# More filler matmuls per step up to step 30 of a recurrent start-up

**Profiler page.** One profiled execution on the slowest core, in us unless ns is written; L12 is line 12 of the kernel. 1 busy time (PEld: TensorE's weight loads), 2 busy tenths in 40 slices (PEclk: granted clock), 3 DMA queues, 4 the chain that ended last, 5 costly groups with the idle time before them and its releaser, 6 DMA issues.

```text
span 589.7 us, 20148 instructions
## 1 busy us (share of the span) xinstructions
PE 525.5 (89%) x7315; PEld 483.4 (82%) x7356; DVE 424.1 (72%) x2402; ACT 352.9 (60%) x1297; POOL 33.6 (6%) x85
## 2 busy tenths in 40 slices
PE   7967887889789898989999989898999998889998
PEld 3736675888679898989888989898989988879998
DVE  4447678767776887878787878787879788664432
ACT  2235345775256676757676767676676767565562
POOL 6000000000000000000000000000000000000000
PEclk9679659699759999999999999999999999999999
DMA  8810101010100101010101010101101010100000
GB/s 204 327 15 6 20 1 20 3 13 10 16 11 6 16 5 17 12 20 3 19 12 17 7 15 16 12 10 12 16 14 13 4 17 13 18 1 3 11 7 10
DMA packets 75118, 14.32 MB, mean 24 GB/s; under 512 B 71411, under 2 KB 74111, under 8 KB 74638
## 3 DMA queue, kind: packets, MB, share of 16 engines
q1 hardware_dynamic: 74566, 11.96, 11.2%
q10 hardware_dynamic: 456, 1.08, 0.6%
HBM read 7.78 MB, written 1.05 MB: 15 GB/s over the span
## 4 chain that ended last, share of the span: by engine, by line
PE 68%; DVE 17%; issue 6%; ACT 6%; DMA 1%; SPq 1%; POOL 0%; DVEq 0%; ACTq 0%; POOLq 0%
PE pH L488 16%; PE pG L488 12%; PE pV L488 12%; PE pY L488 9%; PE pL L488 8%; PE pC L578 5%; PE pS L488 5%; ACT hid L864 2%; PE pC L488 2%; DVE latNlo L976 2%; DVE acc L1073 1%; DVE gB L1137 1%; DVE ghi L1140 1%; DVE glo L1143 1%; ACT gC L879 1%
## 5 line engine op out<-in xcount | busy, mean ns | idle before, releaser
L864 ACT ACTIVATE hid<-pH,b 128x256 f32<-128x256 f32 (+1 forms) x320 | 116.3, 433 | 3.9 <-PE pH L488 3.9
L488 PE MATMUL pY<-w,hid 128*128 128x128 f32 x608 | 85.1, 284 | 0.0
L488 PE MATMUL pH<-ghi,w1hi 128*128 128x256 f16 (+1 forms) x320 | 76.7, 254 | 9.1 <-ACT hid L864 7.3
L488 PE MATMUL pH<-ghi,w1lo 128*128 128x256 f16 (+1 forms) x320 | 77.0, 255 | 0.0
L488 PE MATMUL pH<-glo,w1hi 128*128 128x256 f16 (+1 forms) x320 | 76.9, 255 | 0.0
L488 PEld LDWEIGHTS pY<-w,hid 128*128 128x128 f32 x608 | 74.6, 193 | 0.2
L871 ACT ACTIVATE gT<-pG 128x32 f32<-128x32 f32 x128 | 24.7, 193 | 70.5 <-PE pG L488 70.3
L488 PE MATMUL pV<-w,hid 128*128 128x128 f32 x416 | 58.2, 283 | 0.0
L1124 DVE SCALAR_TENSOR_TENSOR gRZ<-gT,g 128x32 f32<-128x32 f32 x128 | 24.5, 191 | 46.6 <-ACT gT L871 46.0
L1137 DVE TENSOR_TENSOR gB<-gRZ,gC 128x16 f32<-128x16 f32 x128 | 22.5, 175 | 46.9 <-ACT gC L879 44.5
L879 ACT ACTIVATE gC<-pG 128x16 f32<-128x16 f32 x128 | 23.5, 183 | 52.9 <-PE pG L488 52.8
(11 more groups left out here) (177 smaller groups left out, 1569.6 us busy)
## 6 DMA issues: line engine op xcount, KB each, us to landing
w<-in_w SPq DMA_DIRECT2D x2, 2048.0 KB, 13.1
qbd<-qh SPq DMA_DIRECT2D x256, 16.0 KB, 1.9
out<-acc SPq DMA_DIRECT2D x16, 64.0 KB, 1.5
xT<-in_xT ACTq DMA_DIRECT2D x1, 960.0 KB, 8.2
hid<-in_WqT SPq DMA_DIRECT2D x1, 512.0 KB, 5.6
hid<-in_Wout SPq DMA_DIRECT2D x1, 512.0 KB, 10.3
lWh<-in_lWh SPq DMA_DIRECT2D x1, 256.0 KB, 2.8
lWx<-in_lWx SPq DMA_DIRECT2D x1, 256.0 KB, 3.1
```

The costliest lines, as they stand in the source:

```text
L488: return nc.tensor.matmul(o, lhsT=lhsT, rhs=rhs, start=start, stop=stop, skip_group_check=True)
L864: A(hid[:, e % NHID, c, 0:W], pH[half][:, W * at:W * (at + 1)], ACT.Gelu, bias=b1[:, e, c:c + 1], scale=1.0 / SP).then_inc(gelu, 1)
```

**Old kernel.**

| what | value |
|---|---|
| median of 3 runs | 589.59 us (589.52 to 589.71) |
| the profiled execution, its own time | 591.56 us |
| its span in the trace | 589.7 us |
| mean granted clock of TensorE | 0.93 |
| TensorE busy (matmul) | 525.5 us, 89% |
| TensorE weight loads | 483.4 us, 82% |
| VectorE busy | 424.1 us, 72% |
| ScalarE busy | 352.9 us, 60% |
| share of TensorE in the chain that ended last | 68% |

**Computes.**

```python
def step(carry, xw_t):                       # LSTM
    prev_h, prev_c = carry
    a = xw_t + prev_h @ Wh
    i, f, o = (jax.nn.sigmoid(a[:, n*H:(n+1)*H]) for n in range(3))
    g = jnp.tanh(a[:, 3*H:])
    next_c = f * prev_c + i * g
    next_h = o * jnp.tanh(next_c)
...
x = x + attention(LSTM(x))                   # causal, 16 heads of 64, latent of 32
...
def step(h, inp):                            # GRU
    x_t, prop = inp
    comb = jnp.concatenate([x_t, h], axis=-1)
    z = jax.nn.sigmoid(comb @ Wz + bz)
    r = jax.nn.sigmoid(comb @ Wr + br)
    h_cand = jnp.tanh(jnp.concatenate([x_t, r * h], axis=-1) @ Wh + bh)
    h_new = (1.0 - z) * h + z * h_cand
    h_next = jnp.where(prop, jnp.tanh(h_new @ Wp + bp), h_new)   # prop at every 4th step
...
x = x + experts(GRU(x))                      # top 2 of 8, hidden 512
```

**Modification.** Three edits. `startup_fill` gives 2 in every step that isn't a fold, where it gave 1 in steps 12 to 15 and from 18 on (it stands at the end of every step below 30, and once more at the end of steps below 18). A new group of that size comes behind the LSTM's products in steps 0 to 17. And the group ahead of the GRU's candidate, in the steps 18 to 29 that have no values product, has 4 fillers for 2.

```diff
 def startup_fill(k):
-    return 0 if k in FOLDS else 1 if unit_at(k, O_T) is not None or k >= LAG else 2
+    return 0 if k in FOLDS else 2
...
                 if t < LAG:
                     l_step(t)
+                    keep_warm(k, startup_fill(k))
                 if unit_at(k, O_T) is not None:
                     turn_probs(unit_at(k, O_T))
                 if unit_at(k, O_V) is not None:
                     values(unit_at(k, O_V), k)
                 elif LAG <= k < WARM_END:
-                    keep_warm(k, 2)
+                    keep_warm(k, 4)
```

**Effect.** The edit hardly moved the run time (-0.47%).

Over 20 runs each the changed kernel took 588.55 us (585.38 to 593.19) and the kernel before 591.0 us (589.52 to 595.16). The ratio is 0.9953, 95% interval 0.9934 to 0.9972. (The 589.59 us at the head of the document are the median of the first three runs of the kernel before; the 20 spread more.) Both kernels scatter by several microseconds from one execution to the next, so one trace of each says where, and the sets of runs say how much.

The account below looks back on a forecast made before the run. Up to step 30 a serial chain of recurrence steps, set partly by three engines and partly by TensorE and its clock, was taken to bound the kernel. 589.6 + 4 - 5.3 gave 588.3 us, range 582.5 to 594.5 us.

Parts of the forecast that it names:

- The cost: Steps 1 to 29: new fillers mostly free early, 3 us in steps 11 to 17, perhaps 1 us in 18 to 29; together 4 us.
- The gain: Time won where TensorE's clock stays at full: 3 us from 71.30 to 92.12 us, 2 us at 105; up to 5.3 us.
- hardly anything: Window 38:46 us, at clock 0.50 before: next to no time was expected to be won there.
- The drop at 105 us: Behind the stretch where the old fillers end: if the clock's fall to half there doesn't come, 2 us more won.
- the 3 us: Five steps from 71.30 to 92.12 us, mostly at half clock: 3 us won if the clock stays up there.
- The rival: Clock still falls where it did, as waits before can't be filled; fillers cost double, 594 us; chance of slower 0.38.

**Why the prediction was right, and where its terms were off.**

**What decided it.** The 62 new fillers kept TensorE's clock up: of 82 us at half clock they took 30 away, and the kernel got 2.7 us of 591 shorter by the means (ratio 0.9953, 0.9934 to 0.9972). That the clock is the carrier is shown by a kernel with all 62 in place but 64 columns wide for 512: 77.8 us at half, ratio 1.0 (0.9982 to 1.0017). How the 2.7 us come about is an estimate: at 0.27 us for each microsecond at half, the slope over 150 runs of seven kernels, the 30 us are worth 8.2 us, and what is left, 5.5 us, is the price of the fillers in TensorE's stream. With the ends of the slope's interval, 0.24 and 0.30, they are 7.3 and 4.6, or 9.1 and 6.4.

**Direction and time.** Forecast: 588.3 us, faster, by two large terms that nearly cancel. Measured: 588.55 us. Part of that closeness is luck: the forecast started from 589.59 us, the median of three runs, and over 20 runs the kernel before takes 591.0. Of the change itself 1.3 us were forecast, and 2.5 came by the medians. By the estimate both terms were too small. The sum also took its gain of "up to 5.3 us" in full, though 5 of it hung on two conditions, that the clock stays up from 71 to 92 us and that it doesn't drop at 105; the second failed, and the first held, for the most part, in one of two traces. Gains that stood in no term took their place.

**The cost, forecast 4 us.** Estimated at 5.5 us from the runs. The place was right: steps 15 and 16, at the full clock in both kernels, took 6.24 us together for 5.43. The reading that two more fillers ahead of the GRU's candidate fit in the wait for gRZ, the gates that VectorE hands over, was made at one step, 19, and holds there: with only that group enlarged 0.30 us of wait are left behind four fillers, at the full clock. It doesn't hold in steps 18 and 26, where the candidate's product started 0.24 and 0.25 us after gRZ was done, for 0.06 and 0.05 before. The 5.5 us are 0.09 us a filler of the 0.21 that one holds the engine, so by this estimate rather more than half of their time vanishes in waits.

**The gain, forecast up to 5.3 us.** This is the term that was most mis-sized: the estimate from the runs is 8.2. The forecast gave it 3 us for the steps from 71 to 92 us, 2 us for a drop of the clock at 105 us that wouldn't come, and "hardly anything" in 38 to 46.
- The drop at 105 us came all the same: the clock in 102:106 was 0.56 and in 106:110 0.59 in the changed kernel's first trace. The 2 us for it were wrong.
- 42:46 went from 0.50 to 1.00, and the step that fills the GRU's first block, step 18, shrank from 7.74 to 6.22 us, as the clock stayed up through the wait for x1 (58:62: 1.00 for 0.77). The forecast had no term for it, and named waits that can't be filled only as the way to a slower kernel. With the group behind the LSTM's products alone, step 18 took 6.12 us and its gate activation started as early (62.85 us), and the kernel took 589.75 us, ratio 0.9975. But the trace of the kernel with 64 columns has this gain too (6.13 us) and no gain in the whole, so how much of it is due to the fillers is open.
- Steps 21 to 25, the stretch from 71 to 92 us before, took 18.40 us for 20.82 in that trace, near the 3 us. In a second, slower execution the clock was down again in 78:82 (0.50) and the same five steps took 21.31 us. The kernel with 64 columns had 19.71 us there in its trace. So this gain comes in some executions and not in others.
- The sixteen products that multiply the attention's weights together in step 5 took 1.97 us for 3.13 in the first trace, as the clock fell later, and 3.08 in the second. The forecast had no term for this either.
- Behind 122 us, where no filler stands, 28 us at half became 21 and 25 in the two traces of the changed kernel. That part wasn't forecast, and whether it follows from the earlier state or only from shifted times is open.

**The rival**, that the clock falls where it did and the fillers only cost (594 us), didn't come: the mean is 588.6 us. Even in the changed kernel's slowest single run, 593.19 us, the mean clock was 0.948, above that of all 58 runs of the kernel before that have one on record (0.917 to 0.942).

**Which fillers earn it.** The 14 ahead of the candidate alone gave 588.9 us, ratio 0.9959 (0.9934 to 0.9984), against 0.9953 with all 62. The other 48 take 17 us more at half clock away; by the same estimate that is worth 4.6 us and costs 4.1. They move the clock a great deal and the time hardly at all; that they are worth having isn't shown.

The Trainium skill, "TensorE: Matmul & The Clock Gate", section "What's actually happening", says that the throttled state is the default and that activity releases it, and that the pattern varies from run to run. The runs agree on the last point (585.38 to 593.19 us for one kernel, with clocks of 0.965 to 0.948), and on the one before it by the wide and the narrow fillers (51.5 and 77.8 us at half). For the first the trace has a hint: the 20 fillers ahead of step 0 took 6.64 us, 0.33 us each for 0.21 at the full clock, though the granted clock reads 1.00 there. The same page of the Trainium skill, section "Terms", puts the penalty of a stretch at half clock at half of the stretch, 0.5 us for each microsecond; an estimate by that page gives 15 us for the 30. For TensorE's own work the traces come near it (the sixteen products of step 5: 0.46). Over whole kernels the runs show 0.27, and the measurement decides. That the rest is waits and work on other engines, which the clock doesn't touch, fits these two numbers but wasn't tested.

**What to carry to other kernels.**

Account for a warming filler in two columns, microseconds at half clock taken away times the price of one (here 0.27 us on average, by regression over a kernel's own runs), and its place in the stream. Try fillers first where the engine waits right behind them for another engine, and read that wait in each step: the 14 ahead of the candidate did as well as all 62 within the intervals, though they fit in the wait in some steps and overshot it by a quarter of a microsecond in others. And where the clock is in play, compare sets of runs; single executions of one kernel here differ by more than the change is worth.

**What the hardware showed that I had not expected.**

- Within one kernel the time follows the mean granted clock closely: correlation -0.945 over the 20 runs of the changed kernel.
- A high busy share did not mean a full clock: in the kernel before TensorE was busy for 3.18 of 4 us by the records in 78:82, mostly with products of 16 to 128 columns, and the clock there was 0.50. In 98:102 it was busy for 3.21 of 4 us at 1.00.
- The half clock has no single price: 0.46 us for each microsecond in the sixteen products of step 5, which run without a wait between them, and 0.27 on average over whole executions.
- In the first two traces all the difference lies in the first third: from step 53 on the steps have the same lengths to 0.02 us, and the clock is 1.00 from 210 to 580 us in both.
